# Two stages of a state-space tower and expert kernel joined in one program block, with the last sequence's routing chain between the first experts

## The edit

The two functions become one, `tower_and_experts`, in one block. `post_alone` is gone: the eighth sequence's chain is issued from inside the first pass, at the experts that the table `TAIL` gives (expert 0 to expert 20), each piece behind the expert's own work in the queue of its engine; GpSimd does the gate and the two normalising products there, and ScalarE loads its table of functions anew around each use of logarithm or exponential. The first pass needs only tokens of sequences 0 and 1. The weights of groups 0 and 1 (`EARLY`) are split during the scans, one eighth of them beside each sequence, the high part by ScalarE, the low part by GpSimd in two instructions; the groups 2 to 7 are split in the first pass as before, from SBUF that the scans have left. For room, the rings `hs` and `hc` have three buffers and not four, and several temporaries of the tower share one. The first pass is unrolled over its eight groups; before, the middle four were in a loop.

```diff
+EARLY = 2
...
+        DEEP, HC_DEEP, CAST_AHEAD, AHEAD, LAG = 4, 3, 2, 2, 2
...
+        hs = [sb(f"hs{i}", [P, HALVES, T]) for i in range(HC_DEEP)]
+        hc = [sb(f"hc{i}", [P, HALVES, T]) for i in range(HC_DEEP)]
+        early.close()
...
+        w_all = late("w_all", [P, GROUPS * W_GROUP], F16)
+        m = [late(f"m{i}", [P, HALVES, WIDE]) for i in range(BUFS)]
+        m_hi = [late(f"m_hi{i}", [P, HALVES, WIDE], F16) for i in range(BUFS)]
+        m_lo = [late(f"m_lo{i}", [P, HALVES, WIDE], F16) for i in range(BUFS)]
+        o_T = late("o_T", [P, WIDE])
+        o_rows = late("o_rows", [P, FULL_TILES + 1, P])
+
         pair = [bank(f"pair{i}", (P, 2 * 512)) for i in range(2)]
         ysum = [bank(f"ysum{i}") for i in range(HALVES)]
         pre = bank("pre")
...
+"comb_low": 31, "early_high": 12, "early_low": 16,
+        }
+
+
+        TAIL = {
+            "sum_up": 0, "gate": 0, "mean2": 0, "center2": 2, "sq2": 3, "var2": 3, "rsqrt2_scalar": 4,
+            "rsqrt2_vector": 5, "norm2": 5, "out_proj": 6, "residual": 7, "mean3": 7, "center3": 8,
+            "sq3": 9, "var3": 9, "rsqrt3_scalar": 10, "rsqrt3_vector": 11, "norm3": 11, "logits": 12,
+            "x_high": 14, "x_low": 15, "top": 13, "exp": 15, "probs": 14, "exp_again": 15, "drop1": 15,
+            "drop2": 16, "drop3": 16, "weights": 17, "comb_flip": 17, "comb_high": 19, "comb_low": 20,
         }
 
...
+        def early_scalar(act, b, at):
+            if at == WHEN["early_high"] and b < EARLY * SPLITS:
+                if b == 0:
+                    act.wait_ge(out_copied, 2)
+                    act.wait_ge(bias_ready, 1)
+                    act.wait_ge(pick_ready, 1)
+                    act.wait_ge(sel_ready, 2)
+                    act.wait_ge(rw_ready, 1)
+                split_high(act, b // SPLITS, b % SPLITS // 2, b % 2)
+
+        def early_gpsimd(pool, b, at):
+            if at == WHEN["early_low"] and b < EARLY * SPLITS:
+                grp, layer, i = b // SPLITS, b % SPLITS // 2, b % 2
+                pool.wait_ge(split_hi[0], b + 1)
+                pool.tensor_scalar(stage[i][:], stage[i][:], WSCALE, None, ALU.mult).then_inc(early_scaled, 1)
+                pool.wait_ge(early_scaled, b + 1)
+                pool.tensor_tensor(split_part(1, grp, layer, i), staged(layer, i), split_part(0, grp, layer, i), ALU.subtract
+                                   ).then_inc(early_lo, 1)
+
...
+            dve.wait_ge(ev["hc_ready"], done(n - HC_DEEP))
+
+            dve.tensor_tensor_scan(hs[n % HC_DEEP][:].rearrange("p h t -> p (h t)"),
                                    dA[s % DEEP][:].rearrange("p h t -> p (h t)"),
                                    bx, 0.0, ALU.mult, ALU.add
...
-        def post_scalar(act, b, at):
-            if at == WHEN["sq2"]:
+        def post_scalar(act, b, at, when=WHEN):
+            if at == when["sq2"]:
                 act.wait_ge(ev["cen2_ready"], done(b))
                 act.activation(sq2[:], cen2[:], ACT.Square).then_inc(ev["sq2_ready"], 1)
-            if at == WHEN["rsqrt2_scalar"]:
+            if at == when["rsqrt2_scalar"]:
+                if when is TAIL:
+                    act.preload_act_table_set("natural_log_exp_and_others")
                 rsqrt_scalar(act, 2, b, post[:, 0:T])
-            if at == WHEN["sq3"]:
+                if when is TAIL:
+                    act.preload_act_table_set("gelu_and_others")
...
+            if at == when["exp"]:
+                if when is TAIL:
+                    act.preload_act_table_set("natural_log_exp_and_others")
                 act.wait_ge(ev["lg_ready"], done(b))
                 act.activation(ex[:], lg[:], ACT.Exp).then_inc(ev["ex_ready"], 1)
-            if at == WHEN["exp_again"]:
+            if at == when["exp_again"]:
 
                 act.wait_ge(ev["qn_ready"], done(b))
                 for i in range(3):
                     last = act.activation(ew[:, i, :], qn[:, i, 0:EXPERTS], ACT.Exp, scale=-1.0, bias=srec[:, i:i + 1])
                 last.then_inc(ev["ew_ready"], 1)
-            if at == WHEN["comb_high"]:
+                if when is TAIL:
+                    act.preload_act_table_set("gelu_and_others")
+            if at == when["comb_high"]:
...
+                    if early_stage:
+                        early_stage(eng, b, at)
...
+        def wait_split(pe, grp, count):
+
+            if grp < EARLY:
+                pe.wait_ge(early_lo, SPLITS * grp + count)
+            else:
+                pe.wait_ge(split_lo, SPLITS * (grp - EARLY) + count)
...
+        def tensor_group(pe, b, grp, u, first, tail, end, between=None):
+
+            for j in range(GROUP):
+                ahead = j + UP_AHEAD
+                if not (tail and end and ahead >= GROUP):
+                    to_b, to_grp, to_j = b, grp, ahead
+                    if ahead >= GROUP:
+                        to_b, to_grp, to_j = (b + 1, 0, ahead - GROUP) if tail else (b, grp + 1, ahead - GROUP)
+                    if first and not (tail and ahead >= GROUP) and to_j == 0:
+                        wait_split(pe, to_grp, 2)
+                    if first and tail and to_j == 0:
+                        pe.wait_ge(ev["xlo_ready"], done(SEQS - 1))
+                        pe.wait_ge(ev["comb_ready"], done(SEQS - 1))
+                    if to_j == 0:
+                        spread(pe, to_b, to_grp, 1 - u)
+                    up(pe, to_b, to_grp, to_j)
+                if j == 0 and isinstance(grp, int) and grp == 0:
+
+                    tensor_start(pe, b)
+                if first and j % (GROUP // 2) == 0:
+
+                    wait_split(pe, grp, 3 + j // (GROUP // 2))
+                down(pe, b, grp, j, tail and j == GROUP - 1)
+                if first:
+                    post_tensor(pe, SEQS - 1, GROUP * grp + j, TAIL)
+                if between and u == 0 and j == 2:
...
+        def scalar_group(act, b, grp, u, first, tail, end, between=None):
+            for j in range(GROUP):
+                n = EXPERTS * b + GROUP * grp + j
+                gelu(act, b, grp, j)
+                if first and not tail and j in (2, 4) and grp + 1 >= EARLY:
+                    split_high(act, grp + 1, 0, j // 2 - 1)
+                if not (first and isinstance(grp, int) and grp == 0 and j == 0):
+                    if first and n == 1:
+                        act.wait_ge(ev["summed"], done(LAST))
+                    high(act, n - 1, (j - 1) % GROUP)
+                if first:
+                    post_scalar(act, SEQS - 1, GROUP * grp + j, TAIL)
+                if between and u == 1 and j == 1:
...
+        def split_high(eng, grp, layer, i):
+            if grp == 0 and layer == 0:
+                eng.wait_ge(first_in, FIRST_IN)
+            else:
+                eng.wait_ge(stage_in[i], 16 * (LAYERS * grp + layer))
+            if grp >= EARLY:
+                eng.wait_ge(ev["summed"], done(LAST))
+                eng.wait_ge(ev["gated"], done(SEQS - 1))
+            if grp >= POST_GROUP:
+                eng.wait_ge(ev["comb_ready"], done(SEQS - 1))
+            if grp < EARLY or layer == 0:
+                eng.activation(split_part(0, grp, layer, i), staged(layer, i), ACT.Copy, scale=WSCALE
+                               ).then_inc(split_hi[0], 1)
+            else:
+                eng.tensor_scalar(split_part(0, grp, 1, i), staged(1, i), WSCALE, None, ALU.mult
+                                  ).then_inc(split_hi[1], 1)
+
+
+        def split_low(dve, grp, layer, i):
+            at = 2 * (grp - EARLY) + i + 1
+            dve.wait_ge(split_hi[layer], at + (EARLY * SPLITS if layer == 0 else 0))
+            dve.scalar_tensor_tensor(out=split_part(1, grp, layer, i), in0=staged(layer, i), scalar=WSCALE,
+                                     in1=split_part(0, grp, layer, i), op0=ALU.mult, op1=ALU.subtract
+                                     ).then_inc(split_lo, 1)
+
...
+        def vector_group(dve, b, grp, u, first, tail, end, between=None):
+            for j in range(GROUP):
+                n = EXPERTS * b + GROUP * grp + j
+                weigh(dve, b, grp, u, j)
+                if LO_ON[(j - 1) % GROUP] == "dve" and not (first and isinstance(grp, int) and grp == 0 and j == 0):
+                    low(dve, n - 1, (j - 1) % GROUP)
+                if first and grp >= EARLY and j == 0:
+                    split_low(dve, grp, 1, 1)
+                if first and not tail and grp + 1 >= EARLY:
+                    if j in (2, 4):
+                        split_low(dve, grp + 1, 0, j // 2 - 1)
+                    if j in (5, 7):
+                        split_high(dve, grp + 1, 1, j // 2 - 2)
+                    if j == 6:
+                        split_low(dve, grp + 1, 1, 0)
+                if first:
+                    post_vector(dve, SEQS - 1, GROUP * grp + j, TAIL)
+                if between and u == 0 and j == 1:
...
+        def sequence(eng, group, b, first=False, end=False, between=None):
+            if first:
```

(127 more changed lines are left out.)

587 lines of the change are left out of this document (225 added, 362 removed).

## The program it belongs to

```python
h = tdnn(x)                                  # 5-tap convolution, batch norm, ReLU: 8 sequences x 371 frames x 128
y = layernorm(h)                             # the tower: a selective state-space block, 16 states, inner width 256
x_in, z = split(y @ in_proj_w.T)
xc = silu(conv3(x_in) + conv_b)
delta, B, C = split(xc @ x_proj_w.T);  delta = softplus(delta @ dt_w.T + dt_b)
hs = scan(exp(delta * A), delta * xc * B)    # along the frames of one sequence
y = (sum_s(hs * C) + xc * D) * silu(z)
h = h + layernorm(y, ln_g, ln_b) @ out_w.T
t = layernorm(h)                             # the routing chain: which of 64 experts, and their weights
probs = softmax(t @ router_w + router_b)
comb = softmax of the 42 largest probs, 0 elsewhere
out = h + sum_e comb[:, e] * (gelu(t @ w1[e] + b1[e]) @ w2[e] + b2[e])     # 64 experts, hidden width 256
```

## Where the time went without the edit

| | before |
|---|---|
| time, median of 3 (lowest to highest) | 1661.44 us (1661.01 to 1663.61) |
| the profiled execution: its own time / span | 1661.47 us / 1659.4 us |
| mean granted TensorE clock | 0.938 of full speed |
| TensorE matmuls busy (share of the span) | 1442.8 us (87%) |
| VectorE busy | 1130.0 us (68%) |
| ScalarE busy | 1200.4 us (72%) |
| GpSimd busy | 884.9 us (53%) |

### Profiler output for the unedited kernel

One profiled execution on the slowest core, in us unless ns is written; L12 is line 12 of the kernel. 1 busy time (PEld: TensorE's weight loads), 2 busy tenths in 40 slices (PEclk: granted clock), 3 DMA queues, 4 the chain that ended last, 5 costly groups with the idle time before them and its releaser, 6 DMA issues.

```text
span 1659.4 us, 22580 instructions
## 1 busy us (share of the span) xinstructions
PE 1442.8 (87%) x6057; PEld 699.0 (42%) x6057; DVE 1130.0 (68%) x1306; ACT 1200.4 (72%) x1783; POOL 884.9 (53%) x490
## 2 busy tenths in 40 slices
PE   7467778778776654898999999999999999999997
PEld 4224434434433322343444444444444444444443
DVE  1259999999999936998855555555555555555554
ACT  2375665665663315898888888888888888888886
POOL 0025654654654502656656656555566656665664
PEclk9669998998998957999999999999999999999999
DMA  3012211211211202222100000000000000000000
GB/s 86 0 42 56 60 47 42 60 47 42 58 49 43 51 1 76 89 89 88 39 7 1 0 2 6 0 0 1 6 0 0 1 6 0 0 1 7 1 0 7
DMA packets 39560, 46.12 MB, mean 28 GB/s; under 512 B 5836, under 2 KB 37310, under 8 KB 39486
## 3 DMA queue, kind: packets, MB, share of 16 engines
q1 hardware_dynamic: 39486, 45.30, 10.0%
HBM read 43.57 MB, written 1.71 MB: 27 GB/s over the span
## 4 chain that ended last, share of the span: by engine, by line
PE 52%; issue 5%; POOL 4%; ACT 1%; POOLq 0%; DVE 0%; ACTq 0%
PE y L1211 9%; PE y L1212 9%; PE y L1213 9%; PE up L1201 9%; PE up L1203 9%; PE up L1202 9%; POOL m_lo L1325 4%; PE cast L1193 1%; ACT m_hi L1270 0%; PE turned L1227 0%; ACT m L1264 0%; POOLq L1122 0%; ACT w_hi L1301 0%; POOL sel L1413 0%; PE y L1220 0%
## 5 line engine op out<-in xcount | busy, mean ns | idle before, releaser
L1325 POOL TENSOR_TENSOR m_lo<-m,m_hi 128x990 f16<-128x990 f32 x288 | 612.1, 2127 | 403.9 <-ACT m_hi L1270 402.6
L1319 DVE TENSOR_TENSOR m<-m,cast 128x990 f32<-128x990 f32 x384 | 455.0, 1185 | 360.7 <-ACT m L1264 360.5
L1264 ACT ACTIVATE m<-up,b_T 128x495 f32<-128x495 f32 x768 | 496.0, 674 | 134.2 <-PE up L1203 133.6
L1270 ACT CAST m_hi<-m 128x990 f16<-128x990 f32 x384 | 387.4, 1009 | 1.4 <-DVE m L1319 0.6
L782 POOL TENSOR_TENSOR hc<-hs,cs 128x742 f32<-128x742 f32 x128 | 206.9, 1628 | 189.5 <-DVE hs L770 189.5
L1211 PE MATMUL y<-m_hi,w_hi 128*128 128x495 f16 x768 | 288.0, 375 | 22.7 <-POOL m_lo L1325 20.7
L1213 PE MATMUL y<-m_hi,w_lo 128*128 128x495 f16 x768 | 287.8, 375 | 0.0
L1201 PE MATMUL up<-x_hi,w_hi 128*128 (+1 forms) x768 | 287.8, 375 | 0.0
L1202 PE MATMUL up<-x_lo,w_hi 128*128 (+1 forms) x768 | 287.4, 374 | 0.0
L1203 PE MATMUL up<-x_hi,w_lo 128*128 (+1 forms) x768 | 287.2, 374 | 0.0
L1212 PE MATMUL y<-m_lo,w_hi 128*128 128x495 f16 x768 | 287.1, 374 | 0.0
(11 more groups left out here) (204 smaller groups left out, 1114.4 us busy)
## 6 DMA issues: line engine op xcount, KB each, us to landing
cs<-c_rows SPq DMA_DIRECT2D x128, 185.5 KB, 3.0
stage<-in_L_ffn_w_dram SPq DMA_DIRECT2D x32, 512.0 KB, 3.8
out_dram<-o_rows SPq DMA_DIRECT2D x6, 192.0 KB
rows<-in_x_dram SPq DMA_DIRECT2D x1, 704.0 KB, 8.4
rows<-in_x_dram SPq DMA_DIRECT2D x1, 512.0 KB, 6.7
wrow<-in_L_tok_W_dram SPq DMA_DIRECT2D x1, 320.0 KB, 3.1
out_dram<-o_rows SPq DMA_DIRECT2D x5, 55.5 KB
rows<-in_x_dram SPq DMA_DIRECT2D x1, 256.0 KB, 3.5
```

Source lines behind the costliest of these rows:

```text
L1264: act.activation(m[j % BUFS][:, h, :], up_bank[j % 2][h][:, 0:WIDE], ACT.Gelu, scale=1 / (XSCALE * WSCALE), bias=b1_T[:, bass.ds(BLOCKS * ...
L1270: act.copy(m_hi[j % BUFS][:], m[j % BUFS][:]).then_inc(hi_ready, 1)
L1319: dve.tensor_tensor(m[j % BUFS][:], m[j % BUFS][:], cast[u][:, 0:WIDE].unsqueeze(1).broadcast_to([P, HALVES, WIDE]), ALU.mult).then_inc(m_ ...
L1325: eng.tensor_tensor(m_lo[j % BUFS][:], m[j % BUFS][:], m_hi[j % BUFS][:], ALU.subtract).then_inc(lo_ready[LO_ON[j]], 1)
```

## Expected

It put the 46 us latency before the first expert wholly on the path setting the end, with VectorE and ScalarE nearly full in the first pass. Terms: -46 + 13 + 2 - 3 = -34 us, about 1627.5 us; predicted 1627, range 1610 to 1643.

## Measured

New time over old: 0.9923, so faster.

| | before | after |
|---|---|---|
| time, median | 1661.39 us | 1649.14 us |
| ratio, 95% interval | | 0.9923 [0.9908, 0.9938] |
| span of the profiled execution | 1659.4 us | 1645.6 us |
| TensorE matmuls busy | 1442.8 us | 1446.9 us |
| VectorE busy | 1130.0 us | 1115.9 us |

The kernel is 12.3 us faster. 34 us were forecast, and the time lies above the range.

A forecast was written before the change was run, and what follows sets the result against it.

The forecast's parts named there:

- all but 19 us of the chain's latency: First pass: of 46 us latency removed ahead of it, 14 us ScalarE work and 5 us net waits return.
- The latency between the last scan and the first expert would go: Between last scans and first expert matmul: 46 us of latency vanishes, plus 3 us of expert-pipeline start-up already under way.
- The passes behind the first would stay: The five later expert passes, 816.5 us together, stay as they are.
- Splitting two groups of eight early gives back 6 us: First pass: two groups split beforehand save perhaps 6 us, as six groups stay close to the limit.
- The chain adds 14 us of ScalarE's work and 5 us of waits to the pass: First pass: about 7 us ScalarE work plus six 1.28 us table loads, 14 us; waits add 5 us net.
- The discount to 5 us: First pass: two 5 us variance waits plus 2 or 3 us handovers, cut to 5 us by VectorE's early slack.
- A tempting rival, the clock: First 24 experts: TensorE's waits lower its clock, costing 6 to 11 us; posed with a follow-up run, no chance given.
- The scans lose 2 us: Scans, VectorE the limit: one split each on ScalarE and GpSimd per sequence, plus shorter rings, cost 2 us in all.
- The forecast's way to a slower kernel: Scans: splits and rings of three delay each of 128 steps 0.5 us, 64 us, ending about 1690 us; slower 0.04.
- +13: First pass: net lengthening of 13 us, from 197 - 6 + 14 + 5 = 210 us.

## Afterwards

### Why the prediction was wrong

The main cause, stated first: laying the last sequence's routing chain between the experts of the first pass gained nothing. It had been expected to hide all but 19 us of the chain's latency; it only moved that latency into the pass. As changed the kernel took 1649.14 us. With the chain run alone ahead of the first pass, the rest of the change kept (but the gate and the normalising products on VectorE and no table loads in the pass, as in the kernel before), it took 1646.96 us, and with the chain left out 1610.66 us. So the chain costs 36.3 us alone and 38.5 us between the experts. The 12.3 us that were gained do not come from the interleaving, since the kernel with the chain alone gains 14.4: between its profile and that of the kernel before, the seam (from the last scan to the first cast of an expert's high part) is 9.5 us shorter and the first pass over the experts, eight groups of eight, 11.5 us, and all that comes before them 6.4 us longer. How much of this is due to the early splits, the one block and the unrolled loop, no run tells apart.

The direction was right, the size was not. Step by step:

- **The latency between the last scan and the first expert would go (-49 us with the start-up).** Right as a measure of the seam: it was 58.6 us and is 10.1, 48.5 less. 39.0 of them are the chain (49.1 us with the chain alone).
- **The passes behind the first would stay.** Right: 816.5 us in both.
- **Splitting two groups of eight early gives back 6 us.** Too small: without the chain the eight groups of the first pass take 178.4 us against 188.7, 10.3 less. 6.9 of them are in group 0, where the kernel before had 3.8 us of splitting on ScalarE and 3.8 us of waiting for the transfer of the weights. Groups 2 and 4, with which the loop of the kernel before began its rounds, are 1.4 us shorter each. Groups 1 to 6, in which the splits go on, stay at 23.0 us.
- **The chain adds 14 us of ScalarE's work and 5 us of waits to the pass, since VectorE's slack hides part of them.** This is the step that failed: a term of 19 us that measured 38.5. The work was right: 14.4 us (6.5 us of activations and 7.7 us of table loads among them), and it is paid: without the table loads the kernel took 1642.97 us, 6.2 less. The chain's own waits had been put at 5 us for each of two variances and 2 or 3 us more; they measured 13.8 us, 5.2 and 3.7 of them at the variances. The discount to 5 us did not come. And a term was missing altogether. VectorE stands at the chain as well, 7.3 us at the residual and 3.7 at the logits, and it has 12.7 us of the chain's work (67.6 us busy in the first 24 experts against 54.9 without the chain). The experts' products queue behind both, and ScalarE waits 14.0 us for them, where it waits 0.8 us without a chain. Work 14.4, own waits 13.8, waits for VectorE's products 13.2 more, less 2.9 us of waits for TensorE that are used up: 38.5 us.
- **Why the slack does not help** is argued and not shown. Each expert goes through TensorE, ScalarE, VectorE, ScalarE and GpSimd or VectorE in turn, and only two pairs of banks stand between TensorE and ScalarE; TensorE waited 9.6 us for them in the first 20 experts. No run had more buffers.
- **Would better places have given the forecast?** In part. With what reads a result of TensorE three experts behind it and not one or two, the kernel took 1641.70 us, 7.4 less, and the waits for the variances were gone. The rest of the chain then fell on groups 2 and 3, in which the splits go on; there VectorE is busy 55 and ScalarE 51 of 67 us, and they became 8 and 12 us longer than without a chain. The pass is still 32.2 us longer than without one: ScalarE works 15.5 us more and waits 15.3 us more for VectorE.
- **A tempting rival, the clock.** In the first three groups TensorE's granted clock is 0.90, 0.86 and 0.85, with five stretches of 3.4 to 6.8 us at 0.50 (1.2 GHz) in them. With matmuls of zeros laid into TensorE's waits it was 1.00, 1.00 and 0.94, and the three groups took 103.6 us against 104.6, the kernel 1650.65 us. The run shows no gain of the 6 to 11 us that the slow clock would have explained; what the added matmuls cost themselves was not measured apart.
- **The scans lose 2 us.** Too small: 5.7 us, and 0.7 us ahead of them. VectorE is busy 3.9 us more and idle 1.8 us more between the first scan and the last, and no wait of it for a buffer of the shorter rings is seen. VectorE's two products of 128x742 in the series that makes delta, which read and write SBUF while GpSimd splits, went from 1119 and 932 ns to 1362 and 1339 ns, 4.6 us in seven sequences; a small instruction that had been drawn out by GpSimd before, `srec`, gave 2.9 us back, and others took the rest. Moving GpSimd's part of the split elsewhere restored the two products and drew out two others by 9.8 us. The forecast's way to a slower kernel, 0.5 us for each of 128 scans, did not come.

The terms add up: -48.5 for the seam, +28.3 for the first pass (38.6 for the chain, less 10.3), +6.4 up to the end of the scans, -13.8 us between the spans, where -34 had been put together from -49, +13 and +2.

### What to carry to other kernels

In this kernel a dependent chain laid into in-order queues beside other work was not hidden: a piece that reached its engine before its input stopped the main work behind it, and pieces spaced three experts apart still added their work to engines that were near their limit. Before such a change, add up what it removes by itself, and price the chain on every engine that it touches, not only on the fullest: here the version with the chain alone, much simpler, has the same time. And where two engines work in SBUF beside each other, look at what the new place draws out before moving one of them; the one move tried here moved the loss.

### What the runs showed of the hardware

- VectorE's instructions with all operands in SBUF can be drawn out while GpSimd works in SBUF. The second of the two products of 128x742 in the series that makes delta took 932 ns alone. Beside the scaling instruction of GpSimd's split it took 1644 to 1646 ns in four sequences of seven, and 932 ns in the other three, in which the first product had been drawn out, to 1203 to 1817 ns. With the split at the later place, the 128x192 `wm` took 2091 to 2616 ns in the three sequences in which it began beside GpSimd's subtraction, and 351 to 353 ns in the four in which it ran, wholly or for the most part, beside the scaling instruction. One of the three began at 214.67 us, behind the start of the subtraction, and ended 0.21 us after it. The scan, one of whose inputs comes from PSUM, kept 1696 and 1695 ns. The Trainium skill, "SBUF — State Buffer", section "SBUF: two separate sides", says that a VectorE instruction with two SBUF inputs and a GpSimd instruction that reads SBUF exclude each other for a whole instruction. The traces agree for the subtraction and for the scan; beside the scaling instruction three second products of seven and four `wm` of four were not held up.
- A table load took 1283 ns and nothing more: an activation ended at 617.40 us, the load began at 617.42, and the next activation began at 618.72. Six of them left out gave 6.9 us in the three groups. The Trainium skill, "ScalarE: Activation LUTs", section "What ACT_TABLE_LOAD costs", has 1283 ns for the load, as here, and a drain of about 1380 ns with it, which this trace does not show.
- TensorE's granted clock fell to 0.50 five times in the three groups, each time within 1.2 us behind a wait of TensorE of 2.0 to 3.7 us. With the waits filled it was 1.00, 1.00 and 0.94, and the three groups were 1.0 us shorter.
